# The node stage of a two-layer graph network: layer-norm roots by a first guess on VectorE and Newton steps on GpSimd, and a reordered VectorE program

## What was changed

VectorE adds epsilon to the variance, shifts the bits right by one and subtracts them from 0x5f3759df, which gives a first guess of 1/sqrt(var). GpSimd makes three Newton steps of four operations and the shift (two more). ScalarE no longer takes roots. The second norm of one group is woven into the leaky operations of the group before, which move to the start of the round. The ELU leaves out its constant -1, since a layer norm follows that takes away the mean. The normalisations move to other places between ScalarE's tiles and are split 4 + 3. VectorE waits at the start for the eight vectors only, and TensorE waits for the attention block just before the first scores. GpSimd's gathers stand in the same program as its norms, one group ahead.

```diff
@@ gpsimd
-                    for g in range(NG):
+                    link = Chain(pool, m["pl_p"])
+                    def scale_shift(g, k):
+                        pool.wait_ge(ln_in[k], ONE + g + 1)
+                        for _ in range(3):
+                            link(pool.tensor_tensor(tmp[:, k, :], rstd[:, k, :], rstd[:, k, :], ALU.mult))
+                            link(pool.tensor_tensor(tmp[:, k, :], tmp[:, k, :], var[:, k, :], ALU.mult))
+                            link(pool.tensor_scalar(tmp[:, k, :], tmp[:, k, :], -0.5, 1.5, ALU.mult, ALU.add))
+                            link(pool.tensor_tensor(rstd[:, k, :], rstd[:, k, :], tmp[:, k, :], ALU.mult))
+                        link(pool.tensor_scalar(tmp[:, k, :], mv[:, k, :, 0], -1.0, None, ALU.mult))
+                        pool.tensor_tensor(nmr[:, k, :], tmp[:, k, :], rstd[:, k, :], ALU.mult).then_inc(ln_nm[k], 1)
+                    gather(0)
+                    for i in range(-2, NG + 1):
+                        back, front = i - 1, i + 2
+                        if there(back):
+                            scale_shift(back, SECOND)
+                        if there(front):
+                            scale_shift(front, GLOBAL)
+                        if there(back):
+                            scale_shift(back, NEXT)
+                        if there(front):
+                            scale_shift(front, LOCAL)
+                        if there(front + 1):
+                            gather(front + 1)
@@ vector
-                    dve.wait_ge(m["pl_w"], ONE + 16 * NW)
+                    dve.wait_ge(m["vec_w"], ONE + 16 * 8)
...
-                        dve.tensor_scalar(rstd[:, k, :], mv[:, k, :, 1], EPS, None, ALU.add).then_inc(ln_in[k], 1)
-
-                    def scale_shift(g, k):
-                        dve.wait_ge(ln_sqrt[k], ONE + g + 1)
-                        link(dve.reciprocal(rstd[:, k, :], rstd[:, k, :]))
-                        dve.scalar_tensor_tensor(nmr[:, k, :], mv[:, k, :, 0], -1.0, rstd[:, k, :], ALU.mult, ALU.mult).then_inc(ln_nm[k], 1)
+                        link(dve.tensor_scalar(var[:, k, :], mv[:, k, :, 1], EPS, None, ALU.add))
+                        link(dve.tensor_scalar(half[:, k, :], var[:, k, :].bitcast(I32), 1, None, ALU.arith_shift_right))
+                        dve.tensor_scalar(rstd[:, k, :].bitcast(I32), half[:, k, :], -1.0, ROOT_GUESS, ALU.mult, ALU.add).then_inc(ln_in[k], 1)
...
+                    def leaky_and_second_norm(last, g):
+                        if there(last):
+                            leaky(last, 0)
+                            leaky(last, 1)
+                        if there(g):
+                            h = hl[:, g % 3, :, :]
+                            dve.wait_ge(m["M_used"], ONE + ff_at[g] + G)
+                            link(dve.tensor_tensor(h, h, ffo[:, :, :], ALU.add))
+                        if there(last):
+                            leaky(last, 2)
+                            leaky(last, 3)
+                        if there(g):
+                            spread(SECOND, h)
+                        if there(last):
+                            leaky(last, 4)
+                            leaky(last, 5)
+                        if there(g):
+                            moments(SECOND)
+                        if there(last):
+                            leaky(last, 6)
 
                     for i in range(-2, NG + 2):
                         back, mid, front = i - 1, i + 1, i + 2
+                        leaky_and_second_norm(back - 1, back)
+                        if there(front):
+                            global_sum(front)
+                            statistics(GLOBAL, ha[:, front % 3, :, :])
                         if there(back - 1):
                             read_scores(back - 1)
                         if there(back):
-                            second_norm(back)
-                        if there(front):
-                            global_sum(front)
-                        if there(back):
-                            scale_shift(back, SECOND)
-                        if there(front):
-                            statistics(GLOBAL, ha[:, front % 3, :, :])
-                        if there(back):
                             next_sum(back)
-                        if there(front):
-                            scale_shift(front, GLOBAL)
-                        if there(back):
                             next_norm(back)
@@ scalar
                     def elu(g):
                         act.wait_ge(m["elu_in"], ONE + g + 1)
-                        link(act.activation(el[:, :, :], el[:, :, :], ACT.Exp))
-                        act.add(el[:, :, :], el[:, :, :], -1.0).then_inc(m["elu_out"], 1)
+                        act.activation(el[:, :, :], el[:, :, :], ACT.Exp).then_inc(m["elu_out"], 1)
...
                         for t in range(G + 1):
                             if there(mid):
                                 gate_tile(mid, t)
                             if there(back):
+                                if t == 1:
+                                    normalise(back, SECOND, second, second, 0, 4)
                                 if t == 2:
-                                    root(back, SECOND)
-                                if t == 4:
-                                    normalise(back, SECOND, hl[:, back % 3, :, :], hl[:, back % 3, :, :])
-                            if there(front) and t == 5:
-                                root(front, GLOBAL)
+                                    normalise(back, SECOND, second, second, 4, G)
+                            if there(front):
+                                if t == 5:
+                                    normalise(front, GLOBAL, ha[:, front % 3, :, :], ha[:, front % 3, :, :], 0, 4)
+                                if t == 6:
+                                    normalise(front, GLOBAL, ha[:, front % 3, :, :], ha[:, front % 3, :, :], 4, G)
                         for t in range(G + 2):
                             if there(i):
                                 ff_tile(i, t)
+                            if there(back):
+                                if t == 1:
+                                    normalise(back, NEXT, xg, nx, 0, 4, ACT.Relu)
+                                if t == 2:
+                                    normalise(back, NEXT, xg, nx, 4, G, ACT.Relu)
                             if there(front):
-                                if t == 1:
-                                    normalise(front, GLOBAL, ha[:, front % 3, :, :], ha[:, front % 3, :, :])
-                                if t == 4:
+                                if t == 3:
                                     elu(front)
                                 if t == 7:
-                                    root(front, LOCAL)
-                            if there(back):
-                                if t == 2:
-                                    root(back, NEXT)
-                                if t == 5:
-                                    normalise(back, NEXT, xg, nx, ACT.Relu)
+                                    normalise(front, LOCAL, local, local, 0, 4)
                         if there(front):
-                            normalise(front, LOCAL, hl[:, front % 3, :, :], hl[:, front % 3, :, :])
+                            normalise(front, LOCAL, local, local, 4, G)
@@ tensor
                                 if u == 0:
+                                    pe.wait_ge(m["att_w"], ONE + 16 * 2 * H)
```

More of the change, by code:

```diff
@@ L63 @@
 GUARD = 1e-16
+ROOT_GUESS = float(0x5f3759df)
 ONE = 1
@@ L1612, in build @@
             nmr = sb("nmr", [P, 4, G], F32, c)
+            var = sb("var", [P, 4, G], F32, c)
+            half = sb("half", [P, 4, G], I32, c)
+            tmp = sb("tmp", [P, 4, G], F32, c)
             den = sb("den", [P, G, H], F32, c)
@@ L1621, in build @@
             m = {n: sem(n) for n in (
-                "att_zero pl_w dl_p al_p stats_p x1_stored h0_got h0_used x_got elu_in elu_out gate_in blended "
+                "att_zero pl_w vec_w att_w dl_p pl_p x1_stored h0_got h0_used x_got elu_in elu_out gate_in blended "
                 "T_done T_copied M_done M_used F_done F_used scores_done scores_read x1_ready").split()}
-            ln_in, ln_sqrt, ln_nm, ln_out = ([sem(f"{n}{k}") for k in range(4)] for n in ("ln_in", "ln_sqrt", "ln_nm", "ln_out"))
+            ln_in, ln_nm, ln_out = ([sem(f"{n}{k}") for k in range(4)] for n in ("ln_in", "ln_nm", "ln_out"))
             LOCAL, GLOBAL, SECOND, NEXT = range(4)
@@ L1642, in build @@
                     turns, products, hidden = turns + G, products + G, hidden + G
-            NW = 5 + 1 + 8 + 2 * H
+            NW = 5 + 1
             there = lambda g: 0 <= g < NG
@@ L1655, in _ @@
                     for n, v in vecs.items():
-                        sp.dma_start(v[:, :], io[n].partition_broadcast(P)).then_inc(m["pl_w"], 16)
```

(60 more changed lines are left out.)

## The program it belongs to

```python
h_local = elu(agg / (denom + 1e-16) + x + gat_b)
h_local = layer_norm(h_local, ln_local_g, ln_local_b)      # LOCAL
h_attn = layer_norm(x + y[inv], ln_global_g, ln_global_b)  # GLOBAL
gate = sigmoid(h_local @ wl.T + h_attn @ wg.T)
h = gate * h_local + (1.0 - gate) * h_attn
ff = relu(h @ ff1_w.T + ff1_b) @ ff2_w.T + ff2_b
x1 = x_in + layer_norm(h + ff, ln2_g, ln2_b)               # SECOND
n = relu(_layernorm(x1))                                   # NEXT
p = n @ W
scores = leaky_relu(p, 0.2) against the two halves of att, per head

def layer_norm(x, g, b, eps=1e-5):
    return (x - mean(x)) * rsqrt(var(x) + eps) * g + b
```

## Baseline

| what | value |
|---|---|
| median of 3 runs | 5965.18 us (5964.96 to 5977.94) |
| profiled execution | 5977.19 us, span 5975.4 us |
| busy share of the span | PE 71%, DVE 62%, ACT 43%, POOL 57% |
| VectorE's first instruction of the node stage | 3264.00 us |
| one round with all three groups, sum to sum | 3496.94 to 3566.81 us |
| VectorE idle in it for ScalarE's roots | 1.36 + 1.07 + 2.31 us |
| VectorE idle in it for ScalarE's normalisations | 2.79 + 1.68 us |
| VectorE idle in it for transposes and scores from TensorE | 0.42 + 3 x 0.82 + 0.65 + 0.70 us |

### Its profile

One profiled execution on the slowest core, in us unless ns is written; L12 is line 12 of the kernel. 1 busy time (PEld: TensorE's weight loads), 2 busy tenths in 40 slices (PEclk: granted clock), 3 DMA queues, 4 the chain that ended last, 5 costly groups with the idle time before them and its releaser, 6 DMA issues. The chain is left out here.

```text
span 5975.4 us, 115981 instructions
## 1 busy us (share of the span) xinstructions
PE 4262.3 (71%) x22039; PEld 2731.7 (46%) x22040; DVE 3702.4 (62%) x9379; ACT 2553.5 (43%) x6574; POOL 3410.4 (57%) x3545
## 2 busy tenths in 40 slices
PE   6824758888888888878885488567776676676774
PEld 6722224444444444544554477534444444444442
DVE  8875657888888888888883677443333333333334
ACT  1154457777777777777772577300000000000000
POOL 0012027777777777777772010077777777777774
PEclk9756779999999999999997799766677767767776
DMA  2223334444444444443445111133333333333334
GB/s 72 69 76 98 108 125 111 115 120 121 121 121 121 120 122 122 121 122 106 119 110 165 31 50 44 64 106 107 106 107 106 107 106 106 107 107 106 106 107 146
DMA packets 292117, 627.63 MB, mean 105 GB/s; under 512 B 65089, under 2 KB 175901, under 8 KB 291902
## 3 DMA queue, kind: packets, MB, share of 16 engines
q0 software_dynamic: 170032, 475.60, 29.3%
q1 hardware_dynamic: 121998, 150.93, 7.7%
HBM read 548.92 MB, written 77.37 MB: 105 GB/s over the span
## 5 line engine op out<-in xcount | busy, mean ns | idle before, releaser
L1058 POOL DMA_INDIRECT ring<-row_d,idx_stage x1812 | 1760.8, 972 | 899.7 <-issue 495.8
L2071 POOL DMA_INDIRECT ring<-row_d,idx x1612 | 1526.6, 947 | 764.4 <-issue 490.1
L2156 PE MATMUL psAcc<-ring,sel 128*128 x3424 | 1421.2, 561 | 631.8 <-SPq L2102 536.6
L2156 PEld LDWEIGHTS psAcc<-ring,sel 128*128 128x128 f32 x3424 | 841.6, 270 | 1211.1 <-issue 1081.4
L2136 DVE TENSOR_TENSOR acc<-acc,psAcc 128x260 f32 x856 | 364.1, 425 | 1289.7 <-PE psAcc L2156 1267.4
L1168 PE MATMUL psAcc<-wrow,sel 128*128 128x260 f32 x3616 | 1006.0, 401 | 0.6 <-DVE wrow L1155 0.6
L2083 ACT COPY idx<-src_tbl 128x2 uint32 (+1 forms) x806 | 154.3, 192 | 1880.1 <-SPq L2107 1854.5
L1168 PEld LDWEIGHTS psAcc<-wrow,sel 128*128 128x128 f32 x3616 | 631.4, 191 | 235.6 <-DVE wrow L1155 144.7
L1376 PE MATMUL psY<-hc,ident 128*128 128x448 f32 x896 | 463.2, 599 | 223.9 <-DVE hc L1321 223.5
L1155 DVE TENSOR_TENSOR wrow<-ring,psW 128x780 f32<-128x780 f32 (+2 forms) x900 | 620.3, 689 | 0.3 <-ACT psW L1148 0.3
L1068 ACT ACTIVATE square<-iota_b,dst_tbl 128x128 bf16<-128x128 bf16 x1820 | 580.7, 392 | 0.0
(11 more groups left out here) (339 smaller groups left out, 5633.7 us busy)
## 6 DMA issues: line engine op xcount, KB each, us to landing
ring<-row_d,idx_stage POOLq DMA_INDIRECT x1812
ring<-row_d,idx POOLq DMA_INDIRECT x1612
xg<-in_x SPq DMA_DIRECT2D x14, 896.0 KB, 7.1
row_d<-rg SPq DMA_DIRECT2D x7, 924.0 KB, 4.8
row_d<-acc SPq DMA_DIRECT2D x7, 910.0 KB
h_d<-hg SPq DMA_DIRECT2D x7, 896.0 KB, 8.8
hrow<-h_d SPq DMA_DIRECT2D x7, 896.0 KB, 5.0
xs<-hs_d SPq DMA_DIRECT2D x14, 448.0 KB, 4.9
```

Of the source, the lines that this page charges most:

```text
L1058: pool.indirect_dma_start(ring[:, u, t, :], None, row0_d, bass.IndirectOffsetOnAxis(idx_stage[:, u, t:t + 1], 0)).then_inc(gathered[u], 16)
L2071: pool.indirect_dma_start(ring1[:, u, t, :], None, row1_d, bass.IndirectOffsetOnAxis(idx1[:, u, t:t + 1], 0)).then_inc(gathered1[u], 16)
L2156: ins = pe.matmul(psAcc[:, p, 0:ROW], sel1[:, p, t, :], ring1[:, dyn(chunk % SLOTS1, 1), t, :].rearrange("p a r -> p (a r)"), start=(t == ...
```

## Measured

Slower: a run takes 1.4% more time than it did.

The changed kernel took 6045.94 us (6044.21 to 6059.74, 4 runs) against 5965.07 us (5964.68 to 5977.94, 4 runs) before: ratio 1.0135, 95% interval 1.0115 to 1.0155. It is 81 us slower, where 43 us faster had been forecast.

What follows compares the result with a forecast made beforehand. VectorE was taken to set the pace of the seven-group stage. Savings of 12 (start) + 12 (filling) + 14 (steady) + 5 (emptying) = 43 us of 5965.2 gave a forecast of 5923 us, range 5902 to 5948.

Steps and rivals of the forecast that it cites:

- Start: Stage start: VectorE waits 25.87 us for the weights; half of that wait, about 12 us, was counted as saved.
- Filling rounds: VectorE's waits of 10.40 and 10.65 us for a root behind gate tiles go; 12 of the 21 us counted as saved.
- Full rounds: Four steady rounds: filled waits and relieved ScalarE, against 14 GpSimd operations a norm; net about 3.5 us each, 14 us in all.
- Emptying rounds: Last rounds of the seven-group stage: claimed to give about 5 us.
- ScalarE relieved: Steady rounds: eight 1.28 us table loads, roots and the -1 addition (1.7 us) leave ScalarE, shortening tiles only partly on the path.
- The rival named for the other side: GpSimd operations cost nearly 1 us beside VectorE's two-input ones, 14 us a norm; kernel about 6030 us; chance of slower 0.06.

## Afterwards

### Why the prediction was wrong

The main cause: **the layer-norm roots became chains of 14 small GpSimd operations, and VectorE's long operations beside them stretched these chains from 4 us to as much as 17 us, while ScalarE, which takes its work in order, stood at the normalisations.** It stood 13.35 us at the next norm's in one full round, and VectorE's waits for ScalarE rose from 93 to 164 us over the stage, 71 of the 79 us that it lost. The same operations put on VectorE instead took the kernel from 6045.9 to 5970.1 us (ratio to the kernel before 0.9998), although VectorE then had 66 us more work; the node stage went from 674.2 to 592.8 us (595.0 before the change). Part of those 81 us is the gathers, which in the changed kernel stand behind the norms in GpSimd's program: VectorE waited 5.15 and 5.13 us for them in the filling rounds. Holding VectorE still for 4 us a round, until the next norm was done, gave 35 us of the stage back, and its chain took 3.94 us in place of 17.0.

By stretches, cut at VectorE's sum for the global norm (`x + y[inv]`), the stage changed so: 11 us less at the start, 27 us more in the three filling rounds, 28 us more in the first three full rounds, and 35 us more from the last full round to the end. One mispriced step, named under the full rounds, runs through the last three.

Point by point:

- *Start, 12 us less, since VectorE no longer waits for the weights.* Right. The first wait went from 25.87 to 14.51 us, and the gathers now end it.
- *Filling rounds, 12 us less, since VectorE no longer waits for roots behind gate tiles.* Wrong. The waits of 10 us for a root went, but from the first group's sum to the fourth's it took 167.1 us after 140.0. VectorE waited 8.77 and 9.05 us for the gate, since ScalarE stood 8.84 and 8.28 us between the gate's tiles at a normalisation that waited for GpSimd, and 5.15 and 5.13 us for the gathers. With the Newton operations on VectorE it was 136.1 us, though that run gives VectorE seven chains of 2.8 us there. What prompt roots without that work would have given was not measured.
- *Full rounds, 3.5 us less each.* This is the step that failed. The cost of a norm's 14 dependent GpSimd operations was estimated at 3 to 5 us from an operation of 127 ns (not quite the smallest: GpSimd's MEMSETs took 98 to 118 ns), and the waits for the second and local normalisation were to grow by 1 to 2 us at most. Left alone, 14 operations took 3.94 us, so the estimate was right for a free engine. In the program they took 17.0 us for the next norm, 7.4 us for the local and 5.9 us for the second one. The prediction charged a longer chain only to the two waits that VectorE has itself. It gave the next norm credit (1 us), because VectorE no longer waits for its root, and did not follow ScalarE, which stood there 13.35 us with the feed-forward tiles and the exponential behind it. VectorE then waited 10.58 us for the exponential. A round took 78.7 us after 69.9. The terms of this step that have a number, 3 + 1 us less 1 to 2, also give only 2 to 3 us; the rest of the 3.5 us was the relief of ScalarE, to which no number was put. (And 5965.2 - 43 is 5922, not 5923.)
- *Emptying rounds, 5 us less.* Wrong: from the last group's first sum to the end of the stage 253.9 us after 218.7, and 230.9 us with the Newton operations on VectorE. This stretch holds the last full round as well, which took 79.0 us after 70.0, so the emptying rounds lost some 26 us of the 35.
- *ScalarE relieved.* It did lose 75 us of work (348 to 273 us in the stage), and the stage has no table load left, but the time freed went into waiting: ScalarE stood 185 us at normalisations for GpSimd's roots. With the roots left on ScalarE, the weaving, the start and the dropped constant alone brought the kernel to 5949.4 us against 5972.2, ratio 0.9960.
- *The rival named for the other side* (6030 us: chains of 14 us beside VectorE's two-input operations) had the right mechanism on GpSimd and nearly the right time. It was given 0.06. That the time came so close is in part luck: only one of a round's four chains was that long, and it cost time by way of ScalarE, which the rival did not name. Its condition could be read from the trace of before. There 17 two-input operations of 2.02 us a group, 241 of 388 us, made up most of VectorE's work in the stage, and in the steady round five of them follow each other without a gap from 3530.44 us on, soon after the next norm's statistics. GpSimd's issues of a gather, 0.94 to 0.95 us each while VectorE stood idle, took up to 2.39 us beside such an operation:

```profile
3411.57 0.94 POOL L1690 DMA_INDIRECT ha<-yo_d,rank  x1 [0.30 <-issue]
3412.82 2.35 POOL L1690 DMA_INDIRECT ha<-yo_d,rank  x1 [0.30 <-issue]
```

```profile
3412.34 2.02 DVE L1715 TENSOR_TENSOR ha<-ha,v_lng_g 128x1792 f32<-128x1792 f32 x1
```

The new places of the normalisations on ScalarE had their share, but as a multiplier. Put back at their old places, they made the stage 35 us shorter with the late roots of GpSimd, and 12 us longer with the prompt roots of VectorE. What stays open is how the rest of the loss divides between the held operations, the plain length of the chains, the later gathers and TensorE's lower granted clock. With one Newton step in place of three, which leaves out 8 of the 14 operations, the next norm's chain fell by 9 us, far more than the 2.3 us that 8 free operations last. But the time (ratio 1.0033) fell between what held operations and what a merely long chain were expected to give, and the wait for the local normalisation stayed at 7.17 us.

### What to carry to other kernels

A chain of tiny dependent operations moved to GpSimd is not priced by its idle-engine time; count which VectorE operations run beside each link, and add one of their durations for each link that meets one. Look in the trace of before for small operations of that engine that already last longer beside such work. Then follow the result to the engine that consumes it in order, and ask what stands behind it there: a late value that nobody needs yet can still stop an engine that has other work. Where the neighbour's operations are held in this way, the tiny chain can be cheaper on the busy engine itself.

### What the runs showed of the hardware that was not expected

- GpSimd operations of 0.20 us lasted 1.97 to 1.99 us beside VectorE operations of 2.02 us with two SBUF inputs, and 1.05 us beside a `tensor_scalar` of 1.09 us with one. The Trainium skill, page "SBUF — State Buffer", section "Who interferes with whom", lists operations with two SBUF inputs, and `tensor_scalar` in the two-port modes, as contending with GpSimd; the trace agrees for both operations. Beside the batch-norm statistics (2.38 us for seven) they kept their 0.20 us, as that section says of operations with one SBUF input outside the two-port modes.
- The chained operation on 7 elements takes 0.28 us from start to start on GpSimd and 0.20 us on VectorE (0.17 us busy). So the 14 operations take longer on GpSimd even when nothing holds them up: 3.94 us, where they took 2.8 us on VectorE.
- GpSimd's issue of a gather slowed too, beside two VectorE operations of 2.02 us with two SBUF inputs that began at 3305.40 and 3307.45 us:

```profile
3304.54 0.95 POOL L1707 DMA_INDIRECT ha<-yo_d,rank  x1 [0.30 <-issue]
3305.79 2.45 POOL L1707 DMA_INDIRECT ha<-yo_d,rank  x1 [0.30 <-issue]
3308.55 1.75 POOL L1707 DMA_INDIRECT ha<-yo_d,rank  x1 [0.30 <-issue]
3310.60 0.95 POOL L1707 DMA_INDIRECT ha<-yo_d,rank  x1 [0.30 <-issue]
```

The issue of 0.95 us took 2.45 and 1.75 us there. The same section of the Trainium skill reports a probe in which `tensor_tensor` did not stall DMA, and takes the reason as inferred: such an operation takes only the pair's read interface, and descriptor generation needs the write interface. These rows speak against it for a gather with indices.
